# Second layer of every expert with the activations as weights, in an AdaLN block with expert-choice MoE

### What is the reference?

```python
# x: (2, 2048, 256); 16 heads of 16; E = 8 experts, hidden 1024, each expert takes the K = 512 tokens it scores highest
h = _layernorm(x) * (1 + ca) + sa
x = x + ga * attention(h)
h = _layernorm(x) * (1 + cb) + sb
xf = h.reshape(-1, 256)
scores = softmax(xf @ router_w + router_b)
G, idx = jax.lax.top_k(scores.T, K)
toks = xf[idx]
h1 = jax.nn.relu(jnp.einsum('ekh,ehf->ekf', toks, w1) + b1[:, None, :])
eo = jnp.einsum('ekf,efh->ekh', h1, w2) + b2[:, None, :]
contrib = (eo * G[..., None]).reshape(-1, h)
y = jnp.zeros_like(xf).at[idx.reshape(-1)].add(contrib)
return x + gb * y.reshape(b, s, h)          # gb depends on the batch of the token
```

### Which lines change?

The second layer of every expert now has a tile of 128 tokens as weights and w2's 256 columns as the moving operand, and gives tokens as rows at once, in three PSUM banks in turn; no y is turned. b2 comes in by a product of its own (a matrix of 1/64 in all places, by b2 in 64 rows of high parts and 64 rows of low parts) at the head of each sum. DVE makes the contribution of each token tile as soon as its sum is done. w2's high and low part have two buffers each, w1's one. A group of eight one-hot matrices is one instruction; all four groups are made ahead of the hidden tiles; hidden tiles get their low parts two at a time; the list is closed after the sixth hidden tile instead of the seventh; the tokens are turned between the third and the fourth token tile; the gather of expert e + 1 is issued before the scatter of expert e. Half of the spreading of the gates goes from DVE to ACT.

```diff
-w1_h = [kp[:, s, :].rearrange("p (k f) -> p k f", k=KD) for s in range(2)]
+w1_h = kp[:, 0, :].rearrange("p (k f) -> p k f", k=KD)
...
-w1_high, w1_low = sem("w1_high"), sem("w1_low")
+w1_high, w1_low, hid_full = sem("w1_high"), sem("w1_low"), sem("hid_full")
...
 def take_w1_high(act, e):
...
-    nc.scalar.copy(w1_h[e % 2], w1_sb[e % 2]).then_inc(w1_high, 1)
+    if e > 0:
+        act.wait_ge(hid_full, e * NF)
+    nc.scalar.copy(w1_h, w1_sb[e % 2]).then_inc(w1_high, 1)
...
-    lane = sb2("lane", [P, E, NT])
+    lane = sb2("lane", [P, E, NT], BF16)
...
-    w1_l = sb2("w1_l", [P, 2, KD, FF], F32R)
-    b2_col = sb2("b2_col", [P, E * KD])
-    b2_in = sem("b2_in")
+    w1_l = sb2("w1_l", [P, KD, FF], F32R)
...
     def take_w1_low(dve, e):
...
-        nc.vector.tensor_tensor(w1_l[:, e % 2], w1_sb[e % 2], w1_h[e % 2].bitcast(F32),
+        nc.vector.tensor_tensor(w1_l[:], w1_sb[e % 2], w1_h.bitcast(F32),
...
         @block.sync
         def _(sp):
-            sp.dma_start(b2_col[:], b2.rearrange("e (k p) -> p (e k)", p=P)).then_inc(b2_in, 16)
...
-    w2_h = sb2("w2_h", [P, NF, D], F32R)
-    w2_l = sb2("w2_l", [P, NF, D], F32R)
-    gb_tok = sb2("gb_tok", [P, CC, D])
-    contrib = sb2("contrib", [P, CC, D])
+    w2_h = [kp[:, 1, :].rearrange("p (f d) -> p f d", f=NF), sb2("w2_h", [P, NF, D], F32R)]
+    w2_l = sb2("w2_l", [P, 2, NF, D], F32R)
+    b2_p = sb2("b2_p", [P, E, D], F32R)
+    share = sb2("share", [P, P], F32R)
+    gb_tok = v_st[:].rearrange("p n k c -> p (n k c)")[:, 0:CC * D].rearrange("p (c d) -> p c d", c=CC)
+    contrib = b2_row[:, 0:CC, :]
...
-    hid_f = [stage_b[:, 1, 0:CAP], stage_b[:, 1, CAP:2 * CAP], spare[:, 0:CAP], spare[:, CAP:2 * CAP]]
-    y_t = v_st[:].rearrange("p n k c -> p (n k c)")[:, 0:KD * CAP].rearrange("p (d t) -> p d t", d=KD)
+    hid_f = [pair.rearrange("p (f t) -> p f t", f=2) for pair in (stage_b[:, 1, 0:2 * CAP], spare[:, 0:2 * CAP])]
...
-    gather_issued = sem("gather_issued")
-    tok_turned, tok_out, hid_full, hid_out = sem("tok_turned"), sem("tok_out"), sem("hid_full"), sem("hid_out")
+    gather_issued, second_made = sem("gather_issued"), sem("second_made")
+    tok_turned, tok_out, hid_out = sem("tok_turned"), sem("tok_out"), sem("hid_out")
...
-    yt_full, yt_out, y_turned = sem("yt_full"), sem("yt_out"), sem("y_turned")
-    eo_full, eo_out, contrib_ready = sem("eo_full"), sem("eo_out"), sem("contrib_ready")
+    eo_full, contrib_ready, gates_begun = sem("eo_full"), sem("contrib_ready"), sem("gates_begun")
+    share_set, b2_high, b2_done = sem("share_set"), sem("b2_high"), sem("b2_done")
...
-    eo_banks = (4, 5, 7, 4)
-    def y_tile(cc):
-        return bank((7, 0)[cc // 2])[:, cc % 2 * D:(cc % 2 + 1) * D]
+    def eo_tile(at):
+        return bank((4, 5, 7)[at % 3])[:, 0:D]
...
         @block.sync
...
-                sp.wait_ge(w2_low, e * KD + KD)
+                sp.wait_ge(w2_low, e * 2 + 2)
...
-                if e > 0:
-                    scatter(e - 1)
...
-            scatter(last_e)
+                scatter(e)
...
         @block.scalar
         def _(act):
...
-            def take_w2_high(e, d):
+            def take_w2_high(e):
...
+                if e > 1:
+                    act.wait_ge(eo_full, (e - 1) * CC)
+                for half in range(2):
+                    fs = slice(half * (NF // 2), (half + 1) * (NF // 2))
+                    nc.scalar.copy(w2_h[e % 2][:, fs, :], w2_sb[e % 2][:, fs, :]).then_inc(w2_high, 1)
+            def begin_gates(e):
+                act.wait_ge(gather_set, e + 1)
+                act.wait_ge(second_made, e + 1)
...
-                    act.wait_ge(yt_full, (e - 1) * KD + d + 1)
...
-            def take_y(e, d):
...
+                    act.wait_ge(contrib_ready, e * CC)
+                for cc in range(CC):
+                    nc.scalar.activation(gb_tok[:, cc, :], mod_row[:, 0, 3, :], ACT.Copy,
+                                         scale=second[:, 0, e, cc:cc + 1]).then_inc(gates_begun, 1)
...
             def take_hidden(e, f):
...
-                nc.scalar.activation(hid_f[f % HID_BUFS], bank(2 + f % 2), ACT.Relu, bias=bias).then_inc(hid_out, 1)
+                nc.scalar.activation(hid_f[f // 2 % 2][:, f % 2, :], bank(2 + f % 2), ACT.Relu,
+                                     bias=bias).then_inc(hid_out, 1)
...
             def take_hidden_high(e, f):
...
-                nc.scalar.copy(hid_h[:, f, :], hid_f[f % HID_BUFS]).then_inc(hid_high, 1)
-            take_w2_high(0, 0)
+                nc.scalar.copy(hid_h[:, f, :], hid_f[f // 2 % 2][:, f % 2, :]).then_inc(hid_high, 1)
+            take_w2_high(0)
...
-            act.wait_ge(b2_in, 16)
+            nc.scalar.copy(b2_p[:], b2_row[:]).then_inc(b2_high, 1)
...
-                if e == last_e:
-                    take_w2_high(e, 1)
+                begin_gates(e)
...
-                    if f == 5 and e < last_e:
+                    if f == 4 and e < last_e:
...
-                take_w2_high(e, 1)
+                take_w2_high(e + 1)
...
-                take_y(e, 0)
-                take_w2_high(e + 1, 0)
...
-                take_y(e, 1)
...
         @block.vector
         def _(dve):
...
-            dve.sem_inc(eo_out, CC)
...
             def take_tokens_low(e):
...
             def make_one_hot(n, g8):
...
-                for t in range(8):
-                    last = v.tensor_scalar(one_hot[:, g8 % 2, t, :], col_row[:], lane[:, n, g8 * 8 + t:g8 * 8 + t + 1],
-                                           None, ALU.is_equal)
-                last.then_inc(hot, 1)
+                v.tensor_tensor(one_hot[:, g8 % 2], lane[:, n, g8 * 8:(g8 + 1) * 8].unsqueeze(2).broadcast_to([P, 8, P]),
+                                col_row[:].unsqueeze(1).broadcast_to([P, 8, P]), ALU.is_equal).then_inc(hot, 1)
...
             def take_list(n):
...
-                v.tensor_scalar(second[:, 1, n, :], made[:, 0], float(T), None, ALU.is_ge)
+                v.tensor_scalar(second[:, 1, n, :], made[:, 0], float(T), None, ALU.is_ge).then_inc(second_made, 1)
...
             def set_scatter(e):
...
             def spread_gates(e):
-                if e > 0:
-                    dve.wait_ge(contrib_ready, e * CC)
...
-                    last = v.tensor_scalar(gb_tok[:, cc, :], mod_row[:, 0, 3, :], second[:, 0, e, cc:cc + 1], None, ALU.mult)
-                link(last)
-                for cc in range(CC):
+                    dve.wait_ge(gates_begun, e * CC + cc + 1)
...
-            def contribute(e):
-                dve.wait_ge(y_turned, e + 1)
+            def contribute(e, cc):
+                at = e * CC + cc
+                dve.wait_ge(eo_full, at + 1)
+                if e > 0 and cc == 0:
+                    dve.wait_ge(added, e * (16 * CC))
+                v.scalar_tensor_tensor(contrib[:, cc, :], eo_tile(at), gate[:, e, cc:cc + 1],
+                                       gb_tok[:, cc, :], ALU.mult, ALU.mult).then_inc(contrib_ready, 1)
+            def take_w2_low(e):
+                for half in range(2):
+                    dve.wait_ge(w2_high, e * 2 + half + 1)
+                    fs = slice(half * (NF // 2), (half + 1) * (NF // 2))
+                    v.tensor_tensor(w2_l[:, e % 2, fs, :], w2_sb[e % 2][:, fs, :], w2_h[e % 2][:, fs, :].bitcast(F32),
+                                    ALU.subtract).then_inc(w2_low, 1)
+            def take_hidden_low(e, f, many):
+                dve.wait_ge(hid_high, e * NF + f + many)
...
-                    dve.wait_ge(added, e * (16 * CC))
...
-            def take_w2_low(e, d):
...
-            def take_hidden_low(e, f):
...
+                    dve.wait_ge(eo_full, e * CC)
+                v.tensor_tensor(hid_l[:, f:f + many, :], hid_f[f // 2 % 2][:, f % 2:f % 2 + many, :],
+                                hid_h[:, f:f + many, :].bitcast(F32), ALU.subtract).then_inc(hid_low, many)
...
+            v.tensor_scalar(share[:], ident[:], 0.0, 1.0 / HALF, ALU.mult, ALU.add).then_inc(share_set, 1)
...
+            dve.wait_ge(b2_high, 1)
+            v.tensor_tensor(b2_p[HALF:P], b2_row[HALF:P], b2_p[HALF:P].bitcast(F32), ALU.subtract).then_inc(b2_done, 1)
...
-            take_w2_low(0, 0)
+            take_w2_low(0)
...
             for e in range(last_e):
                 place_values(e + 1)
-                make_one_hot(e + 1, 0)
-                make_one_hot(e + 1, 1)
+                for g8 in range(4):
+                    make_one_hot(e + 1, g8)
+                take_hidden_low(e, 0, 2)
+                take_hidden_low(e, 2, 2)
                 set_scatter(e)
-                if e > 0:
-                    contribute(e - 1)
-                make_one_hot(e + 1, 2)
-                take_hidden_low(e, 0)
-                take_hidden_low(e, 1)
-                make_one_hot(e + 1, 3)
-                for f in range(2, 6):
-                    take_hidden_low(e, f)
+                spread_gates(e)
                 take_list(e + 1)
-                for f in range(6, NF):
```

(143 more changed lines are left out.)

6 lines of the change are left out of this document (removed).

### What did one profiled run look like?

How to read it: one execution, slowest core, us unless ns; L and a number is a source line. 1 busy time by engine, 2 the same in 40 slices (tenths; PEclk the granted TensorE clock), 3 DMA queues, 4 the chain that set the end, 5 groups by cost and what they waited for, 6 DMA issues and landing times. The chain is left out here.

```text
span 1738.1 us, 43360 instructions
## 1 busy us (share of the span) xinstructions
PE 1680.3 (97%) x16939; PEld 949.5 (55%) x16939; DVE 1528.3 (88%) x2190; ACT 1287.9 (74%) x2435; POOL 224.9 (13%) x300
## 2 busy tenths in 40 slices
PE   8999999999999999999999999999999997599998
PEld 5645555555555555555555555555555586477777
DVE  5579999999999999999999999999999386678785
ACT  2327888888888888888888888888888824265554
POOL 0422012100010000001000000100000012134344
PEclk9999999999999999999999999999999996699999
DMA  8660443222222233223222233332220332234432
GB/s 267 205 181 20 96 102 46 39 41 42 52 52 41 45 52 50 39 41 65 42 39 39 41 54 52 59 48 40 42 39 12 110 116 72 75 109 105 130 69 37
DMA packets 95721, 122.00 MB, mean 70 GB/s; under 512 B 26124, under 2 KB 72780, under 8 KB 92412
## 3 DMA queue, kind: packets, MB, share of 16 engines
q1 hardware_dynamic: 86556, 109.23, 28.2%
q0 software_dynamic: 6144, 8.39, 2.9%
q10 hardware_dynamic: 2816, 1.61, 0.4%
HBM read 79.36 MB, written 38.54 MB: 68 GB/s over the span
## 5 line engine op out<-in xcount | busy, mean ns | idle before, releaser
L230 DVE TENSOR_REDUCE pmax<-ps 128x2 f32<-128x1024 f32 x1024 | 1192.0, 1216 | 53.5 <-PE ps L223 47.7
L1078 ACT ACTIVATE pt<-ps 128x512 f32<-128x512 f32 x2048 | 1079.0, 600 | 177.6 <-PE ps L584 157.4
L223 PE MATMUL ps<-kp,qp 48*128 48x512 f32 x2048 | 623.7, 460 | 3.0 <-DVE pmax L230 3.0
L1137 PE MATMUL ps<-pt,v_st 128*32 128x256 f32 (+1 forms) x10752 | 589.7, 335 | 0.8 <-ACT pt L1078 0.7
L584 PE MATMUL ps<-qp,kp 50*128 50x512 f32 x2048 | 560.6, 422 | 0.5 <-ACT pt L1078 0.5
L584 PEld LDWEIGHTS ps<-qp,kp 50*128 50x128 f32 x2048 | 293.0, 185 | 264.2 <-ACT pt L1078 262.3
L1137 PEld LDWEIGHTS ps<-pt,v_st 128*32 128x32 f32 x10752 | 266.3, 109 | 260.4 <-issue 187.8
L223 PEld LDWEIGHTS ps<-kp,qp 48*128 48x128 f32 x2048 | 245.9, 184 | 107.9 <-issue 89.0
L213 POOL CAST m_parts<-rowmax_t 128x32 fp32r<-128x32 f32 x64 | 13.4, 209 | 862.8 <-DVE rowmax_t L247 862.8
L446 ACT ACTIVATE pt<-ps,xb 128x512 fp32r<-128x512 f32 x32 | 21.8, 687 | 63.5 <-PE ps L613 55.8
L1520 POOL DMA_INDIRECT y<-contrib,scatter_at x32 | 55.9, 1747 | 98.4 <-DVE contrib L1652 82.7
(11 more groups left out here) (229 smaller groups left out, 1155.2 us busy)
## 6 DMA issues: line engine op xcount, KB each, us to landing
kp<-k_parts SPq DMA_DIRECT2D x186, 128.0 KB, 4.5
v_all<-L_ffn_w SPq DMA_DIRECT2D x16, 1024.0 KB, 5.5
qp<-q_parts SPq DMA_DIRECT2D x186, 64.0 KB, 4.0
k_parts<-pt SPq DMA_DIRECT2D x16, 512.0 KB, 3.3
q_parts<-pt SPq DMA_DIRECT2D x16, 512.0 KB, 2.9
o_rows<-o_sb SPq DMA_DIRECT2D x64, 128.0 KB, 3.4
sums_c<-o_rows SPq DMA_DIRECT2D x512, 0.5 KB
m_rows<-m_parts SPq DMA_DIRECT2D x256, 2.0 KB
```

The costliest lines, as they stand in the source:

```text
L223: last = nc.tensor.matmul(slot[:, half * CH:(half + 1) * CH], qp[rows, r, a * P:(a + 1) * P], kp[rows, r, c * CH:(c + 1) * CH], start=True ...
L230: v.reduce_max(pmax[:, u % 2, 2 * k:2 * k + 2], slot.rearrange("p (f t) -> p f t", f=2), AX.X).then_inc(groups_out, 1)
L1078: nc.scalar.activation(pt[:, s % PTS, half * CH:(half + 1) * CH], bank(n % SCORE_BANKS), ACT.Exp, scale=SCALE).then_inc(scores_out, 1)
L1137: last = mm(acc[32 * j:32 * (j + 1), first * QB:(first + many) * QB], v_st[:, h % NBUF, kt, :], probs[:, :, j * QB:(j + 1) * QB], start=kt ...
```

### How fast was the old version?

| | before |
|---|---|
| median of 3 runs | 1740.69 us (1739.72 to 1744.22) |
| profiled execution | 1739.92 us |
| its span | 1738.1 us |
| PE busy | 1680.3 us (97%) |
| DVE busy | 1528.3 us (88%) |
| ACT busy | 1287.9 us (74%) |
| POOL busy | 224.9 us (13%) |
| granted clock of TensorE, mean | 0.982 |

### What did the forecast say?

TensorE was taken to bound the expert stage; 0.15 - 0.77 - 0.4 + 0.3 = -0.7 us an expert, times seven -5 us, the end -1 us, the start +0.5 us, gave 1735.3 us, range 1730 to 1741.5.

### Faster or slower?

The kernel needs nearly the same time, 0.44% less.

The changed kernel takes 1735.69 us (median of 6 runs, 1733.28 to 1737.48) against 1742.63 us for the kernel before (median of 6 runs, 1739.72 to 1746.52): a ratio of 0.9956, 95% interval 0.9944 to 0.9968 (the two medians by themselves give 0.9960). By the medians it is 6.9 us faster.

The account below looks back on a forecast made before the run.

Parts of the forecast that it names:

- experts 1 to 6: Expert stage: each of seven experts was forecast 0.7 us shorter; the kept table gives these six -4.3 us.
- expert 0, counted like the others: First expert: taken as one of the seven that each get 0.7 us shorter.
- preparation ahead of expert 0: Start of the stage: about 0.5 us of added preparation.
- the end: End of the kernel: loses the y turn and b2's separate addition, -1 us.
- TensorE's waits: Each expert: waits of 0.77 us for a one-hot group and 0.56 us for gathered rows; the gain must come from them.
- new wait: Each expert, where the first one-hot follows the last contribution: about 0.3 us added.
- TensorE's own work: Each expert: new form +0.6 us, b2 products +0.5 us, y transposes and operand change removed; some 0.15 us more in all.
- The wait for the one-hots: Each expert: 0.77 us wait ends, as one-hots precede the hidden tiles and one instruction of about 1.2 us replaces eight.
- The wait for the gathered rows: Each expert: the 0.56 us wait becomes small, -0.4 us in the sum.
- the earlier list: Each expert: the list comes one tile (1.7 us) earlier, but the tokens are wanted some 2.5 us earlier too.
- the load of w2 moved out of the way: Each expert: w2's load moves away from the gather, one reason for a small wait for rows.
- the gather "leading" on GpSimd: Each expert: the gather leads its rivals on POOL, one reason for a small wait for rows.

### Why was the prediction right, and where it was off?

The forecast was 1735.3 us, 1730 to 1741.5; the time was 1735.69 us. That the two lie so close is luck in part. The forecast took 5.4 us off a time before of 1740.69 us (three runs); over six runs that time is 1742.63 us, and the gain is 6.9 us by the medians and 8.2 us in the traces. Its parts were further off than its total:

| part | forecast | in the traces |
|---|---|---|
| experts 1 to 6 | -4.3 us | -8.7 us |
| expert 0, counted like the others | -0.7 us | +1.4 us |
| preparation ahead of expert 0 | +0.5 us | -0.3 us |
| the end | -1.0 us | -0.6 us |
| sum | -5.5 us | -8.2 us |

**The main cause: TensorE's waits.** TensorE was idle for 1.51 us of each expert before and for 0.20 us after, in a stretch of 154 us in the middle of the stage (145.60 us and 152.82 us busy), and an expert became 1.45 us shorter (27.73 to 26.28 us). The forecast named these waits as the source of all the gain, and that was right. It summed them to 0.9 us, with a new wait already taken off. By the starts of the products, which leave out the modelled ends, they gave some 1.7 us: 0.7 us at the one-hots, with the new wait taken off (0.5 us forecast), 0.7 us at the gathered rows (0.4 us forecast), and 0.3 us at the small product that closes the list (nothing forecast).

**TensorE's own work: a small loss, larger than forecast.** The forecast was 0.15 us more for an expert; by the starts it is about 0.4 us. 96 products of 256 columns take 11.8 us where 48 of 512 columns took 11.0 us, and four products of b2 add 0.5 us. The eight transposes of y took 0.9 us. With them put back as mere work in the changed kernel, an expert grew by 0.72 us, a wait of 0.2 us went, and TensorE was busy for 150.00 of 150 us. The forecast had 11.2 us for the 48 products, because it took only the idle time of 0.56 us off for the wait for the rows: from the last product before that wait (1675.43 us) to the first transpose (1676.38 us) are 0.95 us at a pace of 0.23 us, so that the wait held TensorE for 0.72 us. So the form of the second layer that gives the change its name is no gain by itself; the transposes that it saves pay for most of it. The Trainium skill ("TensorE: Matmul & The Clock Gate", section "Back-to-back issue gap") gives for an isolated product the columns divided by 2.4 GHz plus 2.5 ns, by which 256 and 512 columns are an estimate of 109 and 216 ns, and for products paired with weight loads at 512 columns a pace of about 131 ns. This trace shows 120 and 227 ns, so the measurement is near the first and contradicts the second.

**The wait for the one-hots: right that it goes, wrong in why.** The forecast credited the single instruction and the new order of the groups. Alone, in the kernel before, the single instruction did end the wait and made an expert 0.86 us shorter. But with both undone in the changed kernel, an expert took 26.52 us, 0.24 us more, and the fourth group was still in time. What had delayed it were four contributions, 1.66 us of DVE, that stood between the second group and the third, because y was turned only in the next expert's first layer: without them the fourth group began 7.07 us after the expert's first product instead of 8.57 us. The new form makes tokens as rows at once, and the contributions are made as the sums of the second layer come. That is what the new form brings: not less work on TensorE but DVE work at another time. The step that failed is the attribution, which left out the largest effect of the change on DVE's order. For the single instruction the forecast said 1.2 us, and it took 1.22 us; eight comparisons took 1.39 us on average, not the forecast's 1.45 us. The Trainium skill ("VectorE: DVE Perf Modes", section "The TRN2 errata") has for a tensor_tensor add of fp32 the elements plus 151, at 0.96 GHz; for 1024 elements that is an estimate of 1.22 us, and the trace agrees, though these operands are bf16 and broadcast.

**The contributions could not just be moved.** In the kernel before, with the contributions alone moved behind the last group, the wait for the one-hots went and the kernel took 1771.77 us, 1.7% more: the scatters that take the contributions came later, stood ahead of the next gather in GpSimd's program, and TensorE waited 5.3 us for the rows. In the changed kernel three of an expert's four scatters run in its own second layer and the last right behind it (issued at 1651.28 us, 1 us after the next expert's first product). GpSimd then has nothing in front of the gather and waits 10.8 us for the next list:

```profile
1663.59 1.02 POOL L1508 DMA_INDIRECT stage_a<-h_rows,gather_at  x1 [10.76 <-DVE gather_at L1618]
```

**The wait for the gathered rows: gone, and its reason not wholly settled.** The forecast expected 0.4 us of the 0.56 us wait back, and gave the earlier list, the load of w2 moved out of the way, and the gather "leading" on GpSimd. The last is a misreading: the program has gather and scatter in the same order before and after, and only the time of the scatters differs. That time matters: with the single one-hot instruction in the kernel before, the list came earlier, but the gather now had to stand behind the scatters, and the wait for the rows stayed (3.0 us in five waits, for 3.2 us in five). The load of w2 did move. It began at 1670.27 us before, ahead of the fourth gather (1671.37 us), and begins at 1646.78 us after, behind the fourth (1641.15 us). From issue to landing (median us, last number) four gathers at these places took, before and then after:

```profile
stage_a<-h_rows,gather_at POOLq DMA_INDIRECT x4, 4.0
```

```profile
stage_a<-h_rows,gather_at POOLq DMA_INDIRECT x4, 2.8
```

No run moved the load alone, so that its share is not shown. The earlier list was not needed for the rows: with the list one tile later there was still no wait for them. It brought another thing that the forecast lacked. The small product that closes the list no longer waits for ACT's copy, and with the list late an expert was 0.38 us longer.

**The first expert: a loss where a gain was forecast.** The forecast counted expert 0 as one of seven that gain 0.7 us. It took 1.41 us more. It has no y of an expert before it to turn, so the new form saves it no transposes, and its second layer became 0.8 us longer. Its first layer became 0.6 us longer: the first one-hot products came 5.42 us after the first product, for 4.46 us before, and the product that closes the list gave 0.3 us of this back. DVE now makes the low part of all of w2 before the first one-hot of the next list; before, it made half of it there. DVE's timeline of the changed kernel, with TensorE's first product at 1516.68 us:

```profile
1517.38 2.35 DVE L1648 TENSOR_TENSOR w_l<-v_all,kp 128x1024 fp32r<-128x1024 f32 x2
1519.65 0.28 DVE L1603 TENSOR_TENSOR in_quarter<-quarter,codes 128x128 bf16<-128x128 int32 x1
1519.97 0.82 DVE L1605 TENSOR_TENSOR placed<-value,in_quarter 128x640 bf16<-128x640 bf16 x1
1520.83 3.50 DVE L1610 TENSOR_TENSOR stage_b<-lane,col_row 128x1024 bf16<-128x1024 bf16 x3
```

TensorE waits for that group:

```profile
1522.11 0.29 PE L1717 MATMUL ps<-stage_b,placed 128*32 128x128 bf16 x8 [0.81 <-DVE stage_b L1610]
```

In this trace TensorE's two tiles in front of it ran in part at a low granted clock (0.68 between 1515 and 1520 us), but the clock is not the cause: with b2's products left out the granted clock there was 1.00, the wait was 2.37 us, and the group came 5.42 us after the first product as well. That DVE's order makes these 0.96 us is read from these lines; it was not tried with another order.

**The start and the end.** 0.5 us of new preparation were forecast ahead of expert 0, and that stretch became 0.3 us shorter. The single instruction takes 0.6 us off it at the first list (61.6 us with the eight comparisons back in the changed kernel, 61.0 us with the single instruction), so that the rest of the preparation cost 0.3 us. The end gained 0.6 us where 1 us was forecast.

**What stays open.** 8.2 us in the traces stand beside 6.9 us in the medians (5.6 to 9.8 us by the interval of the ratio, 0.0032 and 0.0056 of 1742.6 us). In the traces the stage began anywhere from 1450.8 to 1456.3 us, though the program ahead of it is the same. One step of that can be seen: in the kernel before and in the changed kernel the same eight products of the attention lasted

```profile
130.59 2.00 PE L628 MATMUL ps<-xb,pt 128*128 128x256 f32 x8
```

```profile
130.84 3.68 PE L628 MATMUL ps<-xb,pt 128*128 128x256 f32 x8
```

at a granted clock, between 120 and 135 us, of 1.00 and 0.89. That makes 1.7 us of the 4.8 us between the two; why the clock differed there is open, and so is the rest. With the products of b2 left out, the time fell by 7.7 us against the changed kernel while the stage fell by only 2.5 us, and that difference is not explained.

### What carries over to other kernels?

When one engine is busy nearly all the time, look at the one that feeds it and ask what stands in its queue in front of the next thing wanted: here a result in the wrong layout pushed 1.7 us of another engine's work into the stretch where that engine was needed most. A change of layout that costs the busy engine as much as it saves can still pay by moving the dependent work. And before such work is moved alone, follow it to its last user: the scatter behind the contribution shared a queue with a gather, and moving it late cost 29 us.

### What did the runs show of the hardware that was not expected?

After 5.3 us without products the granted clock of TensorE was 0.53 for the following 5 us (1.2 GHz of 2.4 GHz for most of it), against 1.00 at the same work elsewhere, and the products of 512 columns came every 0.43 us instead of every 0.23 us; eight transposes took 1.97 us instead of 1.09 us.

The same eight products, at the same place of the same stretch of program and behind the same wait of 1.32 us, took 2.00 us in one trace and 3.68 us in another, where the granted clock of these 15 us was 0.89 and not 1.00.
